# Moving a sparsity mask between two layouts: four on-chip transfers in place of a trip through device memory

### Which function is being tuned?

```python
def _gn(v, G=32, eps=1e-5):            # group norm: 32 groups of 4 channels
    v = v.reshape(B, G, C // G, H, W)
    return ((v - mean(v)) / sqrt(var(v) + eps)).reshape(B, C, H, W)

def nm_sparsify_last(t, m=4, n=2):     # of each 4 neighbours keep the 2 largest magnitudes
    a = abs(t.reshape(-1, m))
    thr = top_k(a, n)[0][:, n - 1:n]
    return where((a >= thr) & (a != 0.0), t.reshape(-1, m), 0.0).reshape(t.shape)

# x (16, 128, 112, 112) f32, weight (128, 128, 3, 3); both sparsified over the input channels
xs, ws = sparsify_input(_gn(x)), sparsify_weight(weight)
out = x + conv3x3(xs, ws, padding=1) + bias
```

### What was edited?

Each quarter of the block layout (32 partitions, 4 channels each) goes straight to its 448 columns of all 128 partitions of the channel layout. Before, the whole `mask_b` was stored to device memory and, after the loads of the next block had been issued and the store had landed, read back in the other order. The four transfers are now issued ahead of the loads of the next block. The waits on `mask_moved` count 64 for each chunk in place of 16, and the second chunk's threshold waits for the first mask to have been moved.

```diff
-        mask_dram = nc.dram_tensor("mask_dram", (QUARTERS, P * QPIX), U8).ap()
-        mask_out = mask_dram.rearrange("q (g n) -> (q g) n", g=GROUPS)
-        mask_in = mask_dram.rearrange("q (p n) -> p q n", n=QPIX)
...
             def move_mask(c, following):
 
                 sp.wait_ge(mask_done, c + 1)
-                sp.dma_start(mask_out, mask_b[:, :, :].rearrange("p j n -> p (j n)")).then_inc(mask_out_done, 16)
+                if isinstance(c, int) and c == 1:
+
+                    sp.wait_ge(z_done, 1)
+                for q in range(QUARTERS):
+                    sp.dma_start(mask_c[:, q * QPIX:(q + 1) * QPIX],
+                                 mask_b[GROUPS * q:GROUPS * (q + 1), :, :]).then_inc(mask_moved, 16)
                 if following is not None:
 
                     load_block(*following, xb[:, :, :], xb_loaded)
-                sp.wait_ge(mask_out_done, 16 * (c + 1))
-                if isinstance(c, int) and c == 1:
-
-                    sp.wait_ge(z_done, 1)
-                sp.dma_start(mask_c[:, :].rearrange("p (q n) -> p q n", q=QUARTERS), mask_in).then_inc(mask_moved, 16)
-
...
             def sparse(c, i, p, k):
 
-                dve.wait_ge(mask_moved, 16 * (c + 1))
+                dve.wait_ge(mask_moved, 64 * (c + 1))
```

More of the change, by code:

```diff
@@ L196, in conv_kernel @@
         mask_done = sem("mask_done")
-        mask_out_done = sem("mask_out_done")
         mask_moved = sem("mask_moved")
@@ L288, in _ @@
             load_block(0, 3, xb[:, :, :], xb_loaded)
-            sp.wait_ge(mask_moved, 16)
+            sp.wait_ge(mask_moved, 64)
             move_mask(1, None)
@@ L349, in _ @@
             sum_weights()
-            pool.wait_ge(mask_moved, 16)
+            pool.wait_ge(mask_moved, 64)
             second_image(2)
-            pool.wait_ge(mask_moved, 32)
+            pool.wait_ge(mask_moved, 128)
             second_image(3, 4)
-            pool.wait_ge(mask_moved, 48)
+            pool.wait_ge(mask_moved, 192)
             second_image(5, 6)
@@ L580, in threshold @@
                 if isinstance(c, int) and c == 1:
-                    dve.wait_ge(mask_out_done, 16)
+                    dve.wait_ge(mask_moved, 64)
                 V.tensor_tensor(mask_b[:, :, :], blk, tmp[:, 1:2, :].to_broadcast([P, BLOCK, QPIX]),
```

### What did one profiled run look like?

How to read it: one execution, slowest core, us unless ns; L and a number is a source line. 1 busy time by engine, 2 the same in 40 slices (tenths; PEclk the granted TensorE clock), 3 DMA queues, 4 the chain that set the end, 5 groups by cost and what they waited for, 6 DMA issues and landing times.

```text
span 2017.2 us, 27523 instructions
## 1 busy us (share of the span) xinstructions
PE 1894.1 (94%) x9979; PEld 971.5 (48%) x9979; DVE 1833.6 (91%) x1772; ACT 1207.9 (60%) x1348; POOL 136.2 (7%) x247
## 2 busy tenths in 40 slices
PE   0599999999999999999999999999999999999998
PEld 0244544555445545444545454445544555455554
DVE  7999998999999999999999999899999999999992
ACT  4656666666666656656666665666656666664442
POOL 4000000000000000000000000000000000000000
PEclk9799999999999999999999999999999999999999
DMA  8466666666566666666665665656666566654431
GB/s 255 144 182 186 190 192 177 190 192 187 183 186 184 190 182 187 185 181 192 191 191 182 187 191 180 191 178 192 180 185 193 185 192 185 188 177 129 139 114 73
DMA packets 173030, 362.39 MB, mean 180 GB/s; under 512 B 72032, under 2 KB 144096, under 8 KB 172896
## 3 DMA queue, kind: packets, MB, share of 16 engines
q1 hardware_dynamic: 140640, 155.00, 31.8%
q0 software_dynamic: 32256, 205.54, 27.4%
HBM read 232.03 MB, written 128.45 MB: 179 GB/s over the span
## 4 chain that ended last, share of the span: by engine, by line
DVE 38%; DMA 21%; issue 17%; SPq 11%; ACT 8%; PE 4%; DVEq 0%; POOL 0%; POOLq 0%; ACTq 0%
DMA xb<-x 21%; DVE mask_b L583 11%; SPq L261 10%; ACT xb L385 8%; DVE tmp L567 6%; DVE tmp L568 5%; DVE tmp L578 3%; PE banks L744 3%; DVE tmp L572 3%; DVE x L598 2%; SPq L266 1%; DVE tmp L570 1%; DVE v L608 1%; DVE v L609 1%; DVE v L610 1%
## 5 line engine op out<-in xcount | busy, mean ns | idle before, releaser
L744 PE MATMUL banks<-x,w_hi 128*128 128x444 f16 (+3 forms) x4032 | 835.1, 352 | 0.0
L744 PE MATMUL banks<-v,w_sum 128*128 128x444 f16 (+1 forms) x2688 | 583.3, 353 | 21.7 <-DVE v L610 19.3
L744 PEld LDWEIGHTS banks<-x,w_hi 128*128 128x128 f16 x4032 | 395.7, 98 | 368.2 <-issue 3.7
L385 ACT ACTIVATE xb<-xb,params 128x1792 f32<-128x1792 f32 x110 | 196.8, 1789 | 510.7 <-DMA xb<-x 505.3
L744 PEld LDWEIGHTS banks<-v,w_sum 128*128 128x128 f16 x2688 | 263.0, 99 | 264.3 <-issue 25.4
L429 ACT ACTIVATE junk<-xs,shift 128x1792 f16<-128x1792 f32 x214 | 379.7, 1774 | 7.2 <-DMA xs<-x 6.6
L744 PE MATMUL banks<-v,w_lo 128*128 128x444 f16 (+1 forms) x1344 | 328.5, 353 | 44.5 <-ACT m L408 43.1
L393 ACT ACTIVATE x<-z,params 128x1792 f16<-128x1792 f32 x112 | 200.4, 1790 | 215.8 <-DVE z L592 215.8
L744 PE MATMUL banks<-v,w_hi 128*128 128x444 f16 (+1 forms) x1344 | 328.3, 353 | 0.0
L418 ACT ACTIVATE stage<-banks,bias_s,w_pow 128x896 f32<-128x896 f32 x224 | 241.8, 1080 | 34.6 <-PE banks L800 27.5
L615 DVE TENSOR_TENSOR xs<-xs,stage 128x1792 f32<-128x1792 f32 x112 | 226.1, 2019 | 23.4 <-ACT stage L418 23.4
(11 more groups left out here) (84 smaller groups left out, 1027.5 us busy)
## 6 DMA issues: line engine op xcount, KB each, us to landing
xs<-x POOLq DMA_DIRECT2D x112, 896.0 KB, 4.8
out<-xs POOLq DMA_DIRECT2D x112, 896.0 KB, 3.8
xb<-x SPq DMA_DIRECT2D x440, 224.0 KB, 4.0
mask_dram<-mask_b SPq DMA_DIRECT2D x112, 224.0 KB, 2.1
mask_c<-mask_dram SPq DMA_DIRECT2D x112, 224.0 KB, 4.2
stage<-x SPq DMA_DIRECT2D x4, 224.0 KB, 7.3
xs<-x SPq DMA_DIRECT2D x4, 224.0 KB, 7.8
v<-weight SPq DMA_DIRECT2D x1, 576.0 KB, 3.6
```

The costliest lines, as they stand in the source:

```text
L385: nc.scalar.activation(blk, blk, ACT.Abs, bias=params[:, p, 1:2], scale=1.0).then_inc(abs_done, 1)
L744: return nc.tensor.matmul(dst[:, :, u:v], w, src[:, :, u + dx:v + dx], start=start, stop=stop, skip_group_check=True)
```

### How fast was the old version?

| | |
|---|---|
| time, median of 3 runs | 2023.66 us (2020.96 to 2027.3) |
| the profiled execution: span | 2017.2 us |
| PE busy | 1894.1 us (94%) |
| DVE (VectorE) busy | 1833.6 us (91%) |
| ACT (ScalarE) busy | 1207.9 us (60%) |
| POOL (GpSimd) busy | 136.2 us (7%) |
| DMA moved | 362.39 MB, mean 180 GB/s |
| chain that ended last, by engine | DVE 38%, DMA 21%, issue 17%, SPq 11%, ACT 8%, PE 4% |

### What did the forecast say?

The prediction took the loop from one mask write to the next, not TensorE, to bound the kernel. It added 1.8 us in 108 slots, 194 us, to 2024 us, giving 2218 us, range 2140 to 2275 us.

### What happened to the run time?

The kernel now needs 10.2% more time.

The changed kernel took 2231.76 us in the median (2229.24 to 2235.19, four runs), against 2025.48 us for the kernel before beside it (2020.96 to 2027.95): a ratio of 1.1024, 95% interval 1.1004 to 1.1043. That is 206.3 us more, or 1.91 us for each of the 108 slots in which the block load is waited for. The forecast was 2218 us, within 2140 to 2275.

A forecast was written before the change was run, and what follows sets the result against it.

The forecast's parts named there:

- the loop: Mask write, SyncE's mask store and four load issues, load landing, absolute value, compare, next mask write: 16.70 us, setting the slot.
- The size of the term: SyncE's four mask issues delay the loads 2.1 or 1.1 us; taken: 1.8 us in 108 slots, 194 us.
- almost no slack: From one mask write to the next, 16.70 us, the chain of waits was said to have hardly any spare time.
- Short pieces in the queue: 512 short pieces queued ahead of the block loads may delay the last landing by some tenths of a us; nothing added.
- The way to the other side: Without the old read-back sharing the queue, loads land some 2 us earlier, about 2020 us; chances 0.03 faster, 0.04 within 0.3%.

### Why was the prediction right?

**What set the time.** The main cause is the time that SyncE spends issuing four mask transfers before it may issue the next block's loads: 2.61 us in one turn of the loop read from the trace, in place of 0.38 us for one store. With the same four transfers issued behind the loads the kernel took 1983.88 us, with two of them ahead 2102.11 us, with all four ahead 2231.76 us. So the placement decides: with four transfers ahead of the loads the kernel lost 10% against the kernel before, and with all four behind them it gained 2%.

**The loop, and TensorE off it.** The prediction said that a slot, the work of one chunk, is set by a loop (mask write, issues, block load, absolute value, compare, next mask write), though TensorE is busy for 94% of the span. That held: VectorE's wait for the absolute value, at the end of the load, grew from 109.4 to 320.4 us, as much as the kernel lost, while its busy time stayed at 1834 us. And with the four transfers behind the loads, which takes the old store's 0.38 us out of the loop, the kernel took 39 us less than the kernel before (2022.88 us beside it), while TensorE's busy share in a steady stretch of 1600 us rose from 97.4% to 98.8%. That stretch before, and then with the transfers behind the loads (start:end, length, busy us and instructions of each engine, granted clock, DMA share, GB/s):

```profile
200.00:1800.00 1600.00, 1558.57 (x8219) 797.51 (x8217) 1488.29 (x1411) 1003.06 (x1123) 98.66 (x185) 1.00 0.62 187
...
200.00:1800.00 1600.00, 1581.43 (x8371) 815.68 (x8370) 1516.03 (x1441) 1023.36 (x1142) 99.20 (x186) 1.00 0.59 176
```

The Trainium skill, in "Perfetto Trace Analysis", section "Identifying the Most-Contended Engine", advises to work first on the engine of highest occupancy, and for TensorE not to trust its matmul busy share. This case's trace agrees with the second part: at 97.4% busy there was still room for 39 us.

**The size of the term.** The prediction priced the issue of a mask quarter like that of a block load, 0.57 us and a gap, or like the old store's, 0.33 us. That gave 2.1 or 1.1 us more per slot, and it took 1.8 without saying why. In the turn read, a quarter took 0.60 to 0.61 us, so the upper case was right and still a little low: 2.61 - 0.38 = 2.23 us. The wait grew by only 211.0 / 108 = 1.95 us per slot. The rest fits slack in the kernel before: VectorE waited for the absolute value 93 times there and 108 times afterwards (waits: us in total, times, longest):

```profile
DVE tmp L567 <- ACT xb L385: 109.4, 93, 2.7
...
DVE tmp L561 <- ACT xb L379: 320.4, 108, 4.8
```

So in some turns the first part of the delay was free, and "almost no slack" was slightly too strong. That 1.8 us came near the truth is in part luck: it was a choice between two prices, and two small errors, the price of an issue and the slack, cancel in part. The two prices by themselves would have given about 2251 and 2143 us.

**Short pieces in the queue.** The prediction granted some tenths of a microsecond for the 512 short pieces that the new transfers put ahead of the loads, and added nothing. In the kernel before with its one store cut into as many pieces of 448 bytes, the median landing of the loads was 4.1 us against 4.0 and the time 2043.06 us against 2022.88. So the term is small, a tenth of what the change cost, and leaving it out did little harm.

**The way to the other side.** The prediction's strongest case against itself was that, without the second transfer behind them, the loads land some 2 us sooner. They did not: 4.0 us before and after. The 512 pieces ahead of the loads do not hide such a gain, as they cost 0.1 us of landing in the kernel with the store cut up, and with the four transfers behind the loads the landing was 4.0 us too. The transfer removed had been issued after the last load, and had not been what the loads waited for.

**Splitting a transfer.** The Trainium skill, in "DMA: Bandwidth & Descriptors", section "Rules for kernel authors", says to coalesce many small transfers, and that two transfers to partition halves gain nothing over one. The runs agree: the old store split in four, each 56 KB, took 1.74 us of SyncE in place of 0.38 and made the kernel before 7.0% slower (2164.60 against 2022.88 us). In the Trainium skill, the section "Issuing engines are not separate DMA queues" of the same page calls the time to issue usually small beside the transfer. Here it was not small: an on-chip quarter took 0.60 us to issue beside 2.1 us from issue to landing, and only the issue was on the loop, since the loads could not be issued until it was over.

### What carries over to other kernels?

When one engine issues all DMAs in program order, put the transfer that a loop waits for first, and those with slack behind it; here that order alone was worth 247.9 us (2231.76 against 1983.88). Before splitting a transfer, count its issues and ask what is queued behind them: the time to landing and the bytes do not show this cost, the chain of waits does. A wait that grows by as much as the kernel slows, on an engine whose busy time is unchanged, shows the loop that sets the time, as here (211.0 us of wait against 206.3 us of kernel time).

### What did the runs show of the hardware that was not expected?

**Issue time does not follow the bytes.** A store of the whole mask, 224 KB as the page counts it, took 0.33 us to issue (0.38 us when its layout in device memory cut it into 512 pieces), one quarter of it 0.42 us when another had just been issued and 0.31 us when it was the first, and an on-chip quarter with its change of layout 0.54 to 0.61 us. In four, the store cost SyncE 1.74 us with its gaps, over four times the 0.38 us of the one. The block loads' own issues were a little longer in the three kernels with on-chip transfers, 0.61 to 0.63 us in the median, than in the three with the trip through device memory, 0.57 us, and the kernel with the transfers behind the loads is the fastest all the same. Which part of the issue is spent on what is not shown by these runs. The Trainium skill, in "Perfetto Trace Analysis", section "DMA Instruction — HWDGE (DVE, Sync)", says that the profiled span of such an instruction is the wait for the shared generator, the making of the descriptors and the sequencer's own semaphore writes, and holds no data movement. The rows agree as far as they go: the quarter's row is 0.60 us long while its data land 2.1 us after its issue.

**TensorE's clock gave way a little.** Over the profiled execution the mean granted clock, as a share of full speed, was 0.974 in the changed kernel and 0.981 in the kernel before with its store issued as four quarters; in the kernel before and in the other experiments it was 0.993 to 0.999. In the changed kernel TensorE stands idle 101 times ahead of the matmuls with `w_lo`, which wait for a copy that ScalarE makes after the absolute value. Their group on the page (busy, mean ns | idle time before, releaser):

```profile
L738 PE MATMUL banks<-v,w_lo 128*128 128x444 f16 (+1 forms) x1344 | 339.6, 363 | 193.8 <-ACT m L402 193.5
```

That wait was 43.1 us in the kernel before. One such idle stretch of 2.29 us ended at 209.01 us; from 209 to 212 us the granted clock was 0.50, the lower level of 1.2 GHz, and three of the `w_lo` matmuls took 1.30 us, against 0.73 us at 215.04 us, when the clock was back at 1.00. Not every such wait was followed by this: after one of 2.17 us, which ended at 1019.91 us, the three took 0.74 us. TensorE's busy time in the whole span rose from 1894.1 to 1950.5 us. This is not the cause of the slowdown: with two quarters ahead of the loads and two behind, the clock was 0.999, and the kernel lost in proportion all the same. Whether a part of the last step, from two to four quarters ahead, is due to it stays open. That step cost 129.7 us for 1.38 us more of SyncE per turn (94 us for each), against 118.2 us for 1.23 us (96) from none to two ahead, so no extra is to be seen.
